# GpSimd forms the output's low halves, and VectorE takes most odd residual blocks

**Profile.** One profiled execution on the slowest core, in us unless ns is written; L12 is line 12 of the kernel. 1 busy time (PEld: TensorE's weight loads), 2 busy tenths in 40 slices (PEclk: granted clock), 3 DMA queues, 4 the chain that ended last, 5 costly groups with the idle time before them and its releaser, 6 DMA issues. The chain is left out here.

```text
span 222.1 us, 4854 instructions; the slowest of 8 cores (217.4 to 222.1 us)
## 1 busy us (share of the span) xinstructions
PE 187.3 (84%) x1832; PEld 96.2 (43%) x1832; DVE 164.3 (74%) x361; ACT 130.6 (59%) x210; POOL 110.1 (50%) x123
## 2 busy tenths in 40 slices
PE   0079979999989896989698969796986999699994
PEld 0064436534635352545264525253443344344651
DVE  3669995756687878787858888667778588778363
ACT  2068563566785867576648748375767388556210
POOL 7000394015672828172827574637588276749200
PEclk9999996999999999999879999678899599999999
DMA  5980035411120200000333010000000000000015
GB/s 142 285 280 2 1 89 137 100 48 34 24 56 0 56 0 4 1 0 3 89 99 84 26 30 0 3 2 3 0 0 3 0 3 2 0 3 4 0 73 211
DMA packets 6655, 10.55 MB, mean 47 GB/s; under 512 B 1512, under 2 KB 2664, under 8 KB 6632
## 3 DMA queue, kind: packets, MB, share of 16 engines
q1 hardware_dynamic: 6632, 10.25, 16.1%
HBM read 3.93 MB, written 1.57 MB: 25 GB/s over the span
## 5 line engine op out<-in xcount | busy, mean ns | idle before, releaser
L1046 POOL TENSOR_TENSOR p_lo<-p_f 128x512 f16<-128x512 f32 x78 | 89.4, 1160 | 75.0 <-ACT p_f L680 75.0
L680 ACT ACTIVATE p_f<-score_ps 128x1024 f32<-128x1024 f32 x64 | 65.3, 1020 | 6.3 <-PE score_ps L539 6.3
L841 DVE CUSTOM_DVE_ANT_0 pair_max<-sm_ps,excess 128x512 bf16<-128x512 f32 x64 | 44.0, 687 | 22.8 <-ACT excess L703 16.2
L703 ACT ACTIVATE excess<-sm_ps 128x512 f32<-128x512 f32 x64 | 38.2, 597 | 36.6 <-PE sm_ps L509 35.6
L555 PEld LDWEIGHTS o_ps<-v_sb,p_f 128*128 128x128 bf16 x512 | 39.8, 101 | 18.5 <-issue 12.4
L855 DVE TENSOR_TENSOR p_lo<-p_f 128x512 f16<-128x512 f32 x50 | 46.6, 935 | 1.5 <-ACT p_f L680 1.5
L555 PE MATMUL o_ps<-v_sb,p_f 128*128 128x97 f16 x512 | 47.1, 210 | 0.0
L557 PE MATMUL o_ps<-v_sb,p_lo 128*128 128x49 f16 x512 | 45.4, 191 | 0.0
L539 PE MATMUL score_ps<-qk,kx 48*128 48x512 f16 x128 | 41.2, 400 | 0.0
L533 PE MATMUL score_ps<-qx,kx 112*128 112x512 f16 (+1 forms) x128 | 40.5, 399 | 0.4 <-DVE v_sb L811 0.4
L557 PEld LDWEIGHTS o_ps<-v_sb,p_lo 128*128 128x128 f16 x512 | 39.5, 98 | 0.8
(11 more groups left out here) (137 smaller groups left out, 280.1 us busy)
## 6 DMA issues: line engine op xcount, KB each, us to landing
p_f<-w_qkv_t SPq DMA_DIRECT2D x3, 576.0 KB, 9.7
x_res<-x SPq DMA_DIRECT2D x6, 256.0 KB, 5.7
out<-x_res SPq DMA_DIRECT2D x6, 256.0 KB, 2.1
qk<-qk SPq DMA_DIRECT2D x12, 96.0 KB, 2.3
qx<-qk SPq DMA_DIRECT2D x11, 96.0 KB, 2.3
kx<-qk SPq DMA_DIRECT2D x11, 96.0 KB, 2.3
wp_st<-w_proj_t SPq DMA_DIRECT2D x1, 576.0 KB, 11.6
qx<-qk SPq DMA_DIRECT2D x5, 64.0 KB, 2.0
```

What stands on the lines that cost most here:

```text
L680: nc.scalar.activation(p_f[:, r:r + 2, :].rearrange("p r n -> p (r n)"), score_all[:, b * HALF:(b + 2) * HALF], ACT.Exp, scale=SCALE)\
L703: nc.scalar.activation(excess[:, k % 2, :], sm_ps[0][:], ACT.Relu).then_inc(excess_ready, 1)
L841: nc.vector.tensor_tensor_reduce(pair_max[:, k % 2, :], sm_ps[1][:], excess[:, k % 2, :], 1.0, LEAST, ALU.add, ALU.max, max_row[:, n % 2, ...
L1046: nc.gpsimd.tensor_tensor(p_lo[:, r, :], p_f[:, r, :], p_hi[:, r, :], ALU.subtract).then_inc(plo_pool, 1)
```

**Starting point.**

| | before |
|---|---|
| time, median of 3 runs | 223.19 us (222.92 to 227.96) |
| the profiled execution's own time | 224.01 us |
| span of its slowest core | 222.1 us (cores: 217.4 to 222.1) |
| granted TensorE clock of that core, mean | 0.946 of full speed |
| TensorE busy | 187.3 us, 84% |
| VectorE busy | 164.3 us, 74% |
| ScalarE busy | 130.6 us, 59% |
| GpSimd busy | 110.1 us, 50% |

**Task.**

```python
# x: (8, 384, 32, 32) float32; 8 heads of 48; N = 32 * 32 = 1024 tokens
def attention(x, w_qkv, w_proj, b_proj):
    tokens = x.reshape(B, C, N).transpose(0, 2, 1)
    qkv = (tokens @ w_qkv.T).reshape(B, N, 3, 8, 48).transpose(2, 0, 3, 1, 4)
    q, k, v = qkv[0], qkv[1], qkv[2]
    attn = softmax(einsum('bhnd,bhmd->bhnm', q, k) * 48 ** -0.5)
    out = einsum('bhnm,bhmd->bhnd', attn, v)
    out = out.transpose(0, 2, 1, 3).reshape(B, N, C) @ w_proj.T + b_proj
    return out.transpose(0, 2, 1).reshape(B, C, H, W)

x = x + attention(group_norm(x, groups=32), w_qkv, w_proj, b_proj)
```

**Patch.** VectorE took the odd residual block of three pairs in four, and GpSimd that of the fourth (pairs 2, 6, 10, ... 54). Now VectorE takes all odd blocks but those of pairs 5, 13, 21, ... 53. By these conditions VectorE has 57 blocks in place of 50, and GpSimd 71 in place of 78. The low parts `o_lo` of 15 of the 16 halves are formed by GpSimd in place of VectorE, eight steps of the outer loop after the half's last value step was issued; the last half's stays on VectorE, one period earlier in its order. GpSimd's division of a half stands one block earlier in its order, ahead of an odd block in place of behind it.

```diff
+    KEYS_PAIR = 5
     def low_by_dve(g):
-        return g % 2 == 1 and (g // 2 % 4 != 2 or g >= STEPS - FIRST)
+        return g % 2 == 1 and (g // 2 % 8 != KEYS_PAIR or g >= STEPS - HS)
...
-            def out_low(n):
+            def last_out_low():
+                n = HALVES - 1
                 u, half = divmod(n, NH)
                 dve.wait_ge(ohi_ready, n + 1)
+                dve.wait_ge(olo_ready, n)
                 q, c = slice(half * QT, (half + 1) * QT), slice(u * D, (u + 1) * D)
                 nc.vector.tensor_tensor(o_lo[:, q, c], o_n[:, n % 2], o_hi[:, q, c], ALU.subtract).then_inc(olo_ready, 1)
...
-            for s in range(FIRST_PERIOD, FIRST + STEPS + LAG + DRAIN + 2, 2):
+            for s in range(FIRST_PERIOD, FIRST + STEPS + LAG + DRAIN, 2):
...
-                half = half_done(g, 4)
-                if half is not None:
-                    if half == HALVES - 1:
-                        last_copy(0)
-                    out_low(half)
+                half = half_done(g, 3)
+                if half == HALVES - 1:
+                    last_copy(0)
+                    last_out_low()
...
-            for g in range(STEPS + 1):
+            def out_low(n):
+                u, half = divmod(n, NH)
+                pool.wait_ge(ohi_ready, n + 1)
+                q, c = slice(half * QT, (half + 1) * QT), slice(u * D, (u + 1) * D)
+                nc.gpsimd.tensor_tensor(o_lo[:, q, c], o_n[:, n % 2], o_hi[:, q, c], ALU.subtract).then_inc(olo_ready, 1)
+
+            for g in range(STEPS + 6):
                 if g < STEPS and not low_by_dve(g):
...
-                half = half_done(g - 1, 1)
+                half = half_done(g, 1)
                 if half is not None and half < HALVES - 1:
                     divide(half)
+                half = half_done(g, 4)
+                if half is not None and half < HALVES - 1:
+                    out_low(half)
```

**After the run.** Change in run time: -8.4%.

The changed kernel took 206.32 us (median of 4 runs, 204.34 to 208.76), the kernel before beside it 223.64 us. The ratio is 0.9165, with a 95% interval of 0.9091 to 0.9238: 8.4% less, which is 18.7 us of 223.4 us (the median of the seven runs of the kernel before that stand beside most of the experiments). The forecast was 217.2 us, in a range that began at 212 us, so the direction was right and the gain was three times as large as forecast.

A forecast was written before the change was run, and what follows sets the result against it. It took TensorE, held up 14.9 us by VectorE's maxima, to bound the kernel; all of that back would give 208 us. Expecting about 40%, 6 us: 223.2 - 6 = 217.2 us, range 212 to 222.5 us.

The forecast's parts named there:

- What bounds the kernel: TensorE sets the pace; about once per half its maximum products wait for a bank VectorE's maxima must free, behind `o_lo`.
- The size of that wait: TensorE's maximum products wait 14.9 us in all for the bank, some 1 us per half; all of it gives 208 us.
- The share that comes back: Of TensorE's 14.9 us of waits for the maxima, about 40% was expected back, 6 us.
- the two-bank loop of the maxima stays tight: First reason for expecting only about 40% of TensorE's waits back: the maxima's loop over two banks remains tight.
- The residual blocks: VectorE gains 7 blocks of 0.935 us, 6.5 us, mostly where it stood idle 0.80 us, so they cost little.
- Why `o_lo` was slow: On VectorE ahead of the maximum, `o_lo` took median 1.137 us, shortest 0.340 us; it seems to wait for GpSimd.
- 7.5 us was booked for its `o_lo`: GpSimd loses 8.1 us of residual blocks and gains 15 `o_lo` at about 0.501 us, 7.5 us: even, with 75.0 us idle.
- The way to a slower kernel: VectorE's wait for GpSimd moves to the next residual block: saves 5.1 us, costs 11.0, 229 us; chance of over 2% slower 0.06.
- The clock: A busier TensorE may be granted a lower clock; one reason for expecting only 40% back, no size of its own.

**Why the prediction was wrong in size.**

**The main cause.** The time was lost in one place in nearly every half: VectorE had to finish several operations between two maxima, and TensorE, which has two banks for the products that the maxima read, stood still until the second was done. Before, these gaps were 1.99 us in most halves and 3.17 us where the key differences are formed; over the 13 halves that have such a gap they summed to 32.85 us. After the change they were about 0.97 us and 0.99 to 1.85 us, 14.62 us in all (all read on core 3, one of the eight). The gaps shrank by 18.2 us, core 3's span by 15.8 us, and the kernel's time, which is that of the slowest core, by 18.7 us; that the first and the last agree so closely is in part chance, as the clock shows further down. In five more kernels the gaps shrank by 4.5, 8.3, 8.9, 12.2 and 12.3 us, and the time by 6.5, 11.0, 9.6, 13.9 and 13.4 us. That the place in the order is what costs is shown by one of them: with `o_lo` left on VectorE, and only put behind the next maximum, the kernel took 209.5 us, as against 210.0 with `o_lo` on GpSimd and nothing else changed.

**What bounds the kernel: right.** The prediction said that TensorE sets the pace and is held up about once in a half by a bank that the maxima must free, with `o_lo` right ahead of that maximum. The 13.9 us that the mere reordering of `o_lo` brought bear this out.

**The size of that wait: mis-sized.** The prediction took 14.9 us, the idle time of the matmuls, as all there was to gain (208 us as the bound). The weight loads, which come first and wait for the same bank, stood idle 24.7 us for it on the slowest core, by its list of waits, and 25.5 us on core 3, where it fell to 5.9 us. Nor was the rest of TensorE's time fixed: on core 3 its busy time fell from 182.2 to 177.1 us with the same number of matmuls. The kernel ended below the stated bound.

**The share that comes back: mis-sized, and this is the step that failed most.** The prediction gave 40%, 6 us, first of all since "the two-bank loop of the maxima stays tight". No such tightness showed: on core 3, 19.6 of 25.5 us came back, 77%. An operation of 0.34 to 0.36 us put into the gap 12 times, in the kernel with only `o_lo` moved, cost 3.8 us, so time in the gap counts nearly in full, and what is taken out of it must be credited nearly in full. 15 times 1.137 us of `o_lo`, the 17.1 us that the prediction itself took off VectorE, was a far better guide than a discounted wait. Moving `o_lo` alone brought 13.4 us.

**The residual blocks: counted, not placed.** The prediction booked the new dealing as seven more blocks for VectorE, a small loss. In truth VectorE gets 14 blocks, in periods in which it stood idle (that part was said), and gives away 7, those of the one period in each head in which it also forms the key differences and `o_lo`. The dealing alone made the kernel 11.0 us faster. With seven blocks of another pair given away instead, where only part of the crowding went, it brought 6.5 us. The half of the diff that looked like a cost was nearly as large a gain as the other.

**Why `o_lo` was slow: right.** It was said to wait for GpSimd. Where GpSimd happened to be idle it took 0.36 us, as against 1.08 us in the same place beside three residual blocks. The Trainium skill, SBUF — State Buffer, section "Who interferes with whom", says that a VectorE instruction with two inputs in SBUF contends with a GpSimd instruction that reads SBUF, and that the one issued later waits. The traces agree: VectorE's `o_lo`, `k_diff` and `p_lo`, with two such inputs, took 0.34 to 1.20, 0.42 to 1.29 and 0.67 to 1.58 us, while `pair_max` and the short operation that was added, with one input in PSUM, stayed at 0.67 to 0.69 and 0.34 to 0.36 us.

**GpSimd: nearly right.** 7.5 us was booked for its `o_lo`; it took 10.1, and its divisions rose from 0.501 to 1.018 us in the median. Its busy time rose by 13.4 us in place of staying even, without harm, with 46.7 us still idle. The way to a slower kernel, that the wait would move on to the next residual block, did not come about: VectorE's blocks went from 0.935 to 0.828 us on average. Their median did rise, from 0.687 to 0.792 us, but the longest fell from 1.57 to 1.35 us.

**The clock: no loss, and on the slower cores likely a gain.** A lower clock for a busier TensorE was one reason for the discount. Each die's median of the mean granted clock was 0.965 and 0.961 before and 0.980 on both after; on core 3 it was 0.984 and 0.980. Before, core 3 was granted half the clock (0.50, the lower of its two levels) twice within the loop, at about 110 to 113 and 150 to 154 us, each time from about the end of a wait: TensorE had started one matmul from 108 to 110 us, and two from 148 to 150 us. After, it was so once, at about 112 to 118 us, from the end of the 3.0 us for which TensorE waited for the transfer of a row. The other cores had more such stretches before: core 4, with a mean of 0.946, had the same sum of gaps as core 3 (32.9 us) and a span 4.7 us longer. So on core 3 the clock gave nothing back, but some of the 18.7 us of the kernel, timed by its slowest core, is likely the clock's. How much, no run separates.

**What stays open.** Alone, the two parts bring 13.4 and 11.0 us, 24.4 together, but the change brings 18.7; on core 3 they take 13.3 and 11.3 us off the span, and the change 15.8. The gaps show 2.4 us of this: 12.3 + 8.3 = 20.6 against 18.2, as `k_diff` meets a busier GpSimd (1.29 us after, 0.86 with the dealing alone). The clock may hold some more: with either part alone core 3 had no slow stretch before 195 us, with both it had the one at 112 to 118 us again, worth at most 3.4 us (an estimate: its length times the share of the clock that was missing). The wait for the row is no loss of the combination by itself: it was 2.3 and 1.9 us with either part alone and 3.0 us with both. The rest is not explained.

**What to carry to other kernels.**

Where an engine frees a small ring of buffers for the bottleneck, don't ask how busy it is: add up what stands in its order between two releases, with the durations as the trace shows them, and compare the longest such gap with the others. In these kernels whatever left that gap was gained almost in full, whether it went to another engine or only behind the next release, and the reorder is the cheaper one to try. A moved operation also changes its neighbours: the same `o_lo` took 1.08 us in one order and 0.36 us in another. For a new division of work, place each moved operation in its period before summing; seven blocks less in the crowded period outweighed fourteen more in roomy ones.

**What the runs showed of the hardware.**

- Beside a run of GpSimd operations that read SBUF, a VectorE operation with two SBUF inputs waited for about one of them, not for the run. In 146.28 to 149.82 us before, GpSimd ran three residual blocks in 3.54 us, 1.18 us each, and VectorE's `k_diff` and `o_lo` took 1.15 and 1.08 us within it. No residual block on VectorE took more than 1.58 us (core 3). So each short operation with two SBUF inputs cost about one GpSimd operation, and two short ones in a row cost two. That the engines take turns is read from these lines; no run isolates it.
- The price falls on GpSimd too: its division of 128x192 took 0.50 us alone and 1.02 us beside VectorE's residual blocks, and its residual block 1.03 us at the least and 1.24 us as the median after.
- TensorE's granted clock fell to half at the end of a wait, twice on core 3 before (one matmul started from 108 to 110 us, two from 148 to 150 us) and once within the loop after (none from 110 to 112 us), for some 3 to 7 us each. It did not at every wait: with only `o_lo` moved TensorE waited 2.3 us for the row, at about 113 to 115 us, and the clock stayed at 1.00.
